# Weighted sums of the last stage in PSUM, a last group of three pieces, and reordered programs

### What does this kernel compute?

```python
def attn(x):                       # x: (2, C, L), layer-normalised
    q = jnp.transpose(x, (2, 0, 1))
    scores = jnp.einsum('lnc,lmc->lnm', q, q) / c ** 0.5
    msg = jnp.einsum('lnm,lmc->lnc', jax.nn.softmax(scores, axis=-1), q)
    return x + jnp.transpose(msg, (1, 2, 0))
def ffn(x):
    base = jnp.einsum('bsd,od->bso', x, W_base) + b_base
    weights = sparsemax(jnp.einsum('bsd,ed->bse', x, W_router) + b_router)
    h = jnp.einsum('bsd,edr->bser', x, lora_A)
    return base + jnp.einsum('bser,bse,ero->bso', h, weights, lora_B)
xn = layernorm(x)                  # over L = 2048
return x + attn(xn) * silu(ffn(xn))
```

### What does the change do?

The weighted sums are no longer written over y in the xo slot but into three PSUM banks in turn (two transpose banks and the bank of the reductions). y and the final result lie in slots that x tiles have left, two groups to a slot, and x_t in the slots of the last five rest tiles; each may start as soon as its own slot is free. The last output group is three pieces of 256, 128 and 128 columns in place of two of 256. `base` can do its high part alone, and the programs of all engines are in another order.

```diff
-    XRING, RESTRING, FRING, GRING, WRING, RAWRING, TPBANKS, ZBANKS, BNRING = 10, 5, 8, 12, 3, 2, 3, 3, 4
+    XRING, RESTRING, GRING, WRING, RAWRING, TPBANKS, ZBANKS, BNRING = 10, 5, 12, 3, 2, 3, 3, 4
+    FRING = 2 * RESTRING
+    SRING = 3
+    FOLDS = [2, 2, 2, 2, 2, 2, 2, 2]
+    LAST = ((0, 256), (256, 128), (384, 128))
-        def final(f):
-            slot = xo[:, f % FRING, :]
-            half = f % FRING % 2 * CH
-            return xr[:, f % FRING // 2, half:half + CH], slot[:, 0:CH], slot[:, CH:2 * CH]
+        def y_tile(f):
+            return 2 * (OWN + 3) + f // 2
+        def y_place(f):
+            half = f % 2 * CH
+            return own_cols(y_tile(f))[:, half:half + CH]
+        def xt_tile(f):
+            return TILES - RESTRING + f % FRING // 2
+        def xt_place(f):
+            half = f % 2 * CH
+            return rest_cols(xt_tile(f))[:, half:half + CH]
+        def s_bank(f):
+            return (tp[tp_index(OWN, 0) % TPBANKS], tp[(tp_index(OWN, 0) + 2) % TPBANKS], red)[f % SRING]
...
             def load_xt(f):
                 if f < FRING:
-                    sp.wait_ge(s_red, PAIRS // 2)
+                    wait_stats(sp, xt_tile(f))
                 else:
-                    sp.wait_ge(s_st[f % FRING], 16 * (f // FRING))
+                    added(sp, f - FRING)
...
             load_own(0)
             load_rest(0)
             load_own(1)
             load_rest(1)
+            load_own(2)
+            load_rest(2)
             load_a(0)
             load_a(1)
+            load_w(0, 0)
             load_b(0)
-            load_w(0, 0)
             load_w(0, 1)
             load_w(1, 0)
-            load_own(2)
             load_w(1, 1)
-            load_rest(2)
...
             def put_together(f):
                 if f == 0:
-                    pool.wait_ge(s_red, PAIRS // 2)
                     pool.wait_ge(s_lo, tp_index(OWN - 1, NQ - 1) + 1)
-                if f == 2:
-                    pool.wait_ge(s_hp, 1)
-                if f >= FRING:
-                    pool.wait_ge(s_st[f % FRING], 16 * (f // FRING))
-                q.tensor_tensor(final(f)[1], yt_hi[:, ob, tokens(tb)], yt_lo[:, ob, tokens(tb)], ALU.add)\
+                wait_own_free(pool, y_tile(f))
+                q.tensor_tensor(y_place(f), yt_hi[:, ob, tokens(tb)], yt_lo[:, ob, tokens(tb)], ALU.add)\
                     .then_inc(s_y, 1)
...
             def other_parts(f):
+                if f >= SRING:
+                    act.wait_ge(s_m, f - SRING + 1)
-                y, parts = entries(final(f)[1]), entries(final(f)[2])
+                y, parts = entries(y_place(f)), entries(s_bank(f)[:, :])
...
             def half_s(f):
-                parts = entries(final(f)[2])
-                for n, y in enumerate(entries(final(f)[1])):
-                    v.scalar_tensor_tensor(out=y, in0=y, scalar=hq[:, n * OB + ob:n * OB + ob + 1], in1=parts[n], op0=ALU.mult,
-                                           op1=ALU.add).then_inc(s_s, 1)
+                parts = entries(s_bank(f)[:, :])
+                for n, y in enumerate(entries(y_place(f))):
+                    v.scalar_tensor_tensor(out=parts[n], in0=y, scalar=hq[:, n * OB + ob:n * OB + ob + 1], in1=parts[n],
+                                           op0=ALU.mult, op1=ALU.add).then_inc(s_s, 1)
             def times_gate(f, half=None):
-                y = final(f)[1][:, cols]
-                v.scalar_tensor_tensor(out=y, in0=y, scalar=2.0 / XS, in1=g[:, f % GRING, cols], op0=ALU.mult,
-                                       op1=ALU.mult).then_inc(s_m, 1)
+                v.scalar_tensor_tensor(out=y_place(f)[:, cols], in0=s_bank(f)[:, cols], scalar=2.0 / XS,
+                                       in1=g[:, f % GRING, cols], op0=ALU.mult, op1=ALU.mult).then_inc(s_m, 1)
...
             transposes(0, 2)
+            transposes(0, 3)
+            transposes(1, 0)
             gram_aug(0)
             gram_aug(1)
-            warm(6)
+            transposes(1, 1)
             total_aug()
...
             hidden(0)
-            base(0, 0, 4, tile=0)
+            base(0, 0, 4, tile=0, part="high")
+            base(0, 4, 16, tile=0, part="high")
+            base(0, 0, 4, tile=0, part="low")
             gram(1, 1)
-            base(0, 4, 16, tile=0)
+            base(0, 4, 16, tile=0, part="low")
...
             lora(9)
-            reduce(6)
-            base(10, 0, 12)
-            total(6)
+            base(10, 0, 12)
+            base(11, 0, 2)
+            base(11, 2, 8)
+            base(11, 8, 16)
+            total(6)
+            reduce(5)
+            reduce(6)
+            total(7)
             base(10, 12, 16)
+            reduce(7)
             lora(10)
-            reduce(7)
-            base(11, 0, 2)
+            lora(11)
             dots()
-            base(11, 2, 8)
-            total(7)
-            base(11, 8, 16)
-            lora(11)
             base(12, 0, 16)
...
             base(15, 0, 16, half=1)
             lora(15, half=1)
+            base(15, 0, 16, half=2)
+            lora(15, half=2)
```

More of the change, by code:

```diff
@@ L194, in build @@
         s_ov = sem("s_ov")
-        s_st = [sem(f"s_st{k}") for k in range(FRING)]
+        s_st = [sem(f"s_st{k}") for k in range(8)]
         def own_cols(t):
@@ L244, in z_bank @@
         def z_bank(f, half=None):
-            return z[f % ZBANKS] if f < GROUPS - 1 or half != 1 else tp[(tp_index(OWN, 0) + 1) % TPBANKS]
+            return z[(f + 1) % ZBANKS] if half == 2 else tp[(tp_index(OWN, 0) + 1) % TPBANKS] if f == GROUPS - 1 and half == 1 else z[f % ZBANKS]
         def half_cols(half):
-            return slice(0, CH) if half is None else slice(half * CH // 2, (half + 1) * CH // 2)
+            return slice(0, CH) if half is None else slice(LAST[half][0], sum(LAST[half]))
         def tokens(tb):
@@ L262, in rstd_count, with fold_count, wait_own_free @@
             return t + 1 if t < OWN else OWN + (t // 2 - OWN_PAIRS) + 1
+        group_of = [r for r, pairs in enumerate(FOLDS) for _ in range(pairs)]
+        pairs_before = [sum(FOLDS[:r]) for r in range(len(FOLDS))]
+        folds_before = [sum(2 * (pairs - 1) for pairs in FOLDS[:r]) for r in range(len(FOLDS))]
+        def fold_count(r, j, n):
+            return folds_before[r] + 2 * (j - 1) + n + 1
+        def wait_own_free(engine, t):
+            r = group_of[t // 2]
+            j = t // 2 - pairs_before[r]
+            if j < FOLDS[r] - 1:
+                engine.wait_ge(s_fold, fold_count(r, j + 1, t % 2))
+            else:
+                engine.wait_ge(s_red, r + 1)
         block = ctx.enter_context(nc.Block())
@@ L306, in load_vectors, with added @@
                 sp.dma_start(br[:, :], b_router.rearrange("(a e) -> a e", a=1).to_broadcast([P, E])).then_inc(s_vec, 16)
+            def added(engine, f, half=None):
+                if f in pool_adds:
+                    engine.wait_ge(s_o, pool_adds.index(f) + 1)
+                else:
+                    engine.wait_ge(s_ov, f - len([k for k in pool_adds if k < f]) + 1 + (half or 0))
             def load_xt(f):
@@ L389, in _ @@
             load_w(5, 1)
+            load_rest(26)
+            load_rest(25)
+            load_own(25)
+            load_own(24)
             load_rest(24)
[L391 to L395, removed]
+            load_rest(28)
+            load_w(6, 0)
             load_own(26)
             load_own(27)
+            load_rest(27)
+            load_own(31)
+            load_own(29)
+            load_rest(29)
@@ L428, in _ @@
+            load_xt(15)
+            store(9)
+            store(3)
+            load_xt(12)
+            store(5)
+            store(4)
+            store(0)
+            store(12)
+            store(8)
+            store(13)
+            store(10)
             store(6)
-            load_xt(12)
-            load_xt(13)
-            load_xt(14)
+            store(14)
             store(7)
-            store(8)
-            store(9)
-            store(10)
+            store(15, 0)
             store(11)
-            load_xt(15)
@@ L438, in _ @@
[L438 to L441, removed]
             store(15, 1)
-            for k in range(FRING):
-                sp.wait_ge(s_st[k], 16 * (len(range(k, GROUPS, FRING)) + (k == (GROUPS - 1) % FRING)))
+            store(15, 2)
+            for k in range(8):
+                sp.wait_ge(s_st[k], 16 * (len(range(k, GROUPS, 8)) + (k == (GROUPS - 1) % 8) * (len(LAST) - 1)))
         @block.gpsimd
@@ L499, in pair_factors, with fold @@
                 factors(2 * p, 2, False)
[L501 to L505, removed]
+            def fold(r, j):
+                p = pairs_before[r] + j
+                for n, ready in enumerate((s_e, s_dsq)):
+                    pool.wait_ge(ready, p + 1)
+                    if j > 1:
+                        pool.wait_ge(s_fold, fold_count(r, j - 1, n))
+                    first, second = own_cols(2 * p - 2 + n), own_cols(2 * p + n)
```

(86 more changed lines are left out.)

335 lines of the change are left out of this document (161 added, 174 removed).

### Where does the old version spend its time?

One profiled execution on the slowest core, in us unless ns is written; L12 is line 12 of the kernel. 1 busy time (PEld: TensorE's weight loads), 2 busy tenths in 40 slices (PEclk: granted clock), 3 DMA queues, 4 the chain that ended last, 5 costly groups with the idle time before them and its releaser, 6 DMA issues.

```text
span 260.3 us, 4518 instructions; the slowest of 8 cores (254.7 to 260.3 us)
## 1 busy us (share of the span) xinstructions
PE 239.1 (92%) x1567; PEld 140.5 (54%) x1567; DVE 225.6 (87%) x380; ACT 169.1 (65%) x290; POOL 137.5 (53%) x227
## 2 busy tenths in 40 slices
PE   0397979999999999998999999999997999999992
PEld 0276978887997554442444443443342444444682
DVE  0689999999899996899889979998757799999996
ACT  1027559697946999679698988539477795311430
POOL 2230036269400762198773298857838697752960
PEclk9999999999999999999999999999999999999998
DMA  5999899996958889996997797999601313576143
GB/s 85 302 249 342 263 217 336 306 262 166 245 140 195 167 168 189 254 329 154 194 233 238 208 287 223 204 226 275 277 0 42 122 40 119 158 249 216 68 161 123
DMA packets 17303, 52.28 MB, mean 201 GB/s; under 512 B 2176, under 2 KB 2688, under 8 KB 17280
## 3 DMA queue, kind: packets, MB, share of 16 engines
q1 hardware_dynamic: 17280, 51.99, 72.4%
HBM read 47.78 MB, written 4.19 MB: 200 GB/s over the span
## 4 chain that ended last, share of the span: by engine, by line
DVE 34%; PE 20%; DMA 18%; issue 9%; ACT 8%; POOL 4%; DVEq 4%; SPq 2%; ACTq 0%; POOLq 0%
DMA xo<-x_nat 18%; DVE xo L1050 10%; DVE bn L877 6%; PE hb L1288 4%; DVE w_lo L944 4%; PE tp L1268 4%; DVE xo L1041 3%; PE z L1392 3%; DVE xo L1039 3%; PE z L1393 3%; PE z L1394 3%; PE hb L1290 2%; ACT junk L640 2%; DVEq L879 2%; DVE xo L1058 2%
## 5 line engine op out<-in xcount | busy, mean ns | idle before, releaser
L1392 PE MATMUL z<-yt_hi,w_hi 128*128 128x512 f16 (+2 forms) x304 | 101.9, 340 | 1.5 <-DVE yt_lo L954 1.2
L1394 PE MATMUL z<-yt_hi,w_lo 128*128 128x512 f16 (+2 forms) x304 | 101.9, 340 | 0.0
L1393 PE MATMUL z<-yt_lo,w_hi 128*128 128x512 f16 (+2 forms) x304 | 101.9, 340 | 0.0
L506 POOL TENSOR_TENSOR xo<-xo 128x1024 f32<-128x1024 f32 x16 | 39.3, 2473 | 29.3 <-DVE xo L1034 17.4
L1392 PEld LDWEIGHTS z<-yt_hi,w_hi 128*128 128x128 f16 x304 | 30.1, 99 | 30.8 <-issue 5.7
L877 DVE BATCH_NORM_STATS2 bn<-xo 128x6 f32<-128x512 f32 x50 | 31.6, 674 | 13.7 <-DMA xo<-x_nat 13.7
L1394 PEld LDWEIGHTS z<-yt_hi,w_lo 128*128 128x128 f16 x304 | 29.7, 98 | 25.4
L1393 PEld LDWEIGHTS z<-yt_lo,w_hi 128*128 128x128 f16 x304 | 29.7, 98 | 23.6
L476 POOL TENSOR_SCALAR ve<-mv 128x2 f32<-128x2 f32 (+1 forms) x20 | 6.2, 311 | 58.0 <-DVE mv L880 45.5
L649 ACT ACTIVATE yt_hi<-tp 128x512 f16<-128x512 f32 x32 | 17.7, 592 | 24.8 <-PE tp L1268 24.7
L877 DVE BATCH_NORM_STATS2 bn<-xr 128x6 f32<-128x512 f32 x50 | 31.8, 678 | 0.0
(11 more groups left out here) (145 smaller groups left out, 399.3 us busy)
## 6 DMA issues: line engine op xcount, KB each, us to landing
xo<-x_nat SPq DMA_DIRECT2D x32, 512.0 KB, 10.0
xr<-x_nat SPq DMA_DIRECT2D x32, 512.0 KB, 10.6
w_raw<-w_t SPq DMA_DIRECT2D x16, 512.0 KB, 14.7
xr<-x_t SPq DMA_DIRECT2D x16, 256.0 KB, 4.4
out_t<-xo SPq DMA_DIRECT2D x15, 256.0 KB, 3.0
g<-a_t SPq DMA_DIRECT2D x2, 512.0 KB, 12.2
b_pre<-lora_b SPq DMA_DIRECT2D x1, 320.0 KB, 8.3
out_t<-xo SPq DMA_DIRECT2D x2, 128.0 KB, 1.9
```

What stands on the lines that cost most here:

```text
L506: q.tensor_tensor(second, second, first, ALU.add).then_inc(s_fold, 1)
L1392: mm(out, w_hi[:, w, ks], yt_hi[:, k, cols], start=(k == 0 and (start == 0 or f == GROUPS - 1)), stop=False)
L1393: mm(out, w_hi[:, w, ks], yt_lo[:, k, cols], start=False, stop=False)
L1394: mm(out, w_lo[:, w, ks], yt_hi[:, k, cols], start=False, stop=False)
```

### What were the times without the change?

| | |
|---|---|
| time, median of 3 | 261.46 us (261.02 to 263.02) |
| span of the profiled execution, slowest core | 260.3 us (cores 254.7 to 260.3) |
| TensorE busy | 239.1 us (92%) |
| VectorE busy | 225.6 us (87%) |
| ScalarE busy | 169.1 us (65%) |
| GpSimd busy | 137.5 us (53%) |
| DMA, mean over the span | 201 GB/s; 215 GB/s in the first 20 us |
| load of half an x tile, issue to landing | 10.0 us (512 KB, median) |
| load of half the adapter matrix a, issue to landing | 12.2 us (512 KB, median) |
| store of half a block, issue to landing | 1.9 us (128 KB, median) |

### What was predicted before the run?

The prediction took the order of small steps around an otherwise full TensorE to bound the kernel. Its terms, -2.0 - 1.0 - 0.6 + 1.0 + 0.3 = -2.3 us, gave 259.2 us, between 256.3 and 263.0 us.

### What happened to the run time?

Run time went up by 1.1%.

The changed kernel is slower: its ratio to the kernel before is 1.0106, 95% interval 1.0069 to 1.0143, about 2.8 us of 262 us. The median of all its 18 runs, 287.88 us, doesn't measure the change: in ten of them cores of a die ran at a lower clock and took over 280 us, two more took over 269 us, and the ratio compares the six that are left, at 264.07 to 265.8 us, with runs of the kernel before that were not so disturbed.

A forecast was written before the change was run, and what follows sets the result against it.

The forecast's parts named there:

- The start: Before the first hidden product: 1 MB of tile 2 queued ahead of the adapter matrices makes it wait, about +1.0 us net.
- The way in which the prediction said it could come out slower: At the start: first products delayed by the full 1 MB transfer, never regained, 263.1 us; slower by over 1% had chance 0.11.
- The waits for low halves: TensorE's 1.2 us of standing behind VectorE's low halves: half of it counted as gained, -0.6 us.
- The reductions: Last reductions go behind eleven groups of base matmuls, so most of TensorE's 2.1 us behind GpSimd's folds goes, -2.0 us.
- The tail: After the last matmuls: backlog of about 0.5 us gone and narrower last piece, about 0.5 us, together -1.0 us.
- Two narrow pieces: Last output group: two pieces of 128 columns cost TensorE perhaps 0.3 us more than one of 256.
- The freed VectorE: Last stage: sums written to PSUM free VectorE by some 10 us, but TensorE ends at about 255.6 us all the same.

### Why was the prediction wrong?

The prediction was 259.2 us, 2.3 us less than before, in a range of 256.3 to 263.0 us. The kernel took 1.06% more, about 2.8 us, and 264.07 to 265.8 us in the runs compared. The mechanisms at the end of the kernel held; the two terms for its first third, a start 1.0 us later and low halves that wait 0.6 us less, failed.

**The main cause** is the new order of the programs up to the completion of the first output group. With that order alone put back to what it was on every engine but GpSimd, and all else as changed, the kernel took 0.9924 of the time of before (0.989 to 0.9958), where the changed kernel itself on the same chip took 1.0115 (1.0071 to 1.0159): 1.9%, or 5.0 us. The order costs in three linked ways. The 1 MB of tile 2 goes ahead of the adapter matrices, and the first adapter product starts at 28.5 us in place of 25.2 (mean of eight cores). VectorE's low halves (the second float16 part of the transposed tiles, which TensorE multiplies) come later, most of all at 50 to 75 us, so that TensorE waits 2.6 and 2.0 us for them on the slowest core, where it waited 1.2 and 0.5 us. The traces show why they come late, though no run put VectorE's order back alone: its new program has statistics of later tiles ahead of them, and on seven of eight cores it stands for the load of such a tile, up to 4.2 us at a time, which it did on no core before. And the granted clock falls to half on five of eight cores, at 20 to 36 us, where TensorE has its early waits.

The start and the low halves each suffice to make the first output group late, as two kernels show, each on another chip than the changed one and beside the kernel before. With only tile 2's loads moved ahead in the otherwise unchanged kernel, the first product came 5.3 us late and the first group as much (85.1 to 90.4 us), and the ratio was 1.0209. With the changed kernel's start put back as it was (up to the first half of the second group, GpSimd excepted), the first product was on time (24.9 us), the first group still 3.1 us late, and the ratio 1.0084 (1.0048 to 1.0121), hardly below the changed kernel's 1.0106. Only with the rest of the order up to the first group put back too did it fall to 0.9924. So mending the late start alone gains little as long as VectorE's order stays. How the 5.0 us divide among start, low halves and clock was not measured one by one; the warm-up matmuls, which also moved, were put back only together with the start.

That the clock goes with the waits is seen in the rows of the timeline. Eight matmuls of the same product, at 2.4 GHz in the kernel before:

```profile
20.89 0.62 PE L1300 MATMUL z<-w_raw 128*128 128x128 bf16 x8
```

and at 1.2 GHz in the changed one, behind a wait of 1.60 us for the adapter matrix:

```profile
21.27 1.14 PE L1345 MATMUL z<-g 128*128 128x128 bf16 x9 [1.60 <-DMA g<-a_t]
...
24.14 1.01 PE L1345 MATMUL z<-w_raw 128*128 128x128 bf16 x8
```

The Trainium skill, page "TensorE: Matmul & The Clock Gate", section "HAM oscillation — how this bites in real kernels", tells of a kernel in which waits for loads send TensorE back to its lower clock, so that the work behind them starts cold. The traces agree: with only tile 2's loads moved ahead, in the otherwise unchanged kernel, TensorE waited 6.2 us for the adapter matrix on the slowest core, and its clock there was 0.50 of full at 20 to 25 us.

**The second cause** is the gates of groups 10 and 11, which ScalarE makes behind the exponentials and three weighted parts. Group 13 waits 1.6 us for one. Moved ahead of the exponentials, they gave 0.93% (0.9924 to 0.9831, the intervals apart) in the kernel with the old order up to the first group, and 0.64% (1.0084 to 1.002, the intervals overlapping) in the one with the old start.

Point by point:

- **The start, put at +1.0 us "since VectorE has other work then": the first step that failed.** The first product came 3.3 us later in the mean and 4.0 us on the slowest core (25.6 to 29.6 us), and the half clock wasn't thought of at all. The way in which the prediction said it could come out slower, a delay by the full transfer of 1 MB, was right for this step; its 4.9 us are more than the 3.3 measured, and near the 5.3 that the two loads cost with nothing else moved. It gave 263.1 us, below the 264.07 to 265.8 measured, since it kept all the gains, and weighed 0.11.
- **The waits for low halves, put at half of 1.2 us gained: the second step that failed.** They grew instead, on the slowest core to 2.6 us of one kind and 2.0 us of another, and with the old start put back the first group still came 3.1 us late behind such waits. A term for an order whose VectorE program wasn't followed had no ground.
- **The reductions, 2.0 us gained.** The mechanism held: the waits are gone. The size was read from one core. With the order of before up to group 0 and the changed order behind it, the stretch from group 0 to group 12 shrank from 134.6 to 133.4 us in the mean of the cores, 1.2 us, not 2.0. The later order also has a wait of its own there, for ScalarE's sum of squares near 204 us, of 2.4 us on one core and 0.9 us on another.
- **The tail, 1.0 us gained.** Right, a little more: from the last matmul's end to the end it was 4.7 us and is 3.3 us, 1.4 us gained. The stores before ended 2.5 us behind VectorE's last step, not 3.
- **Two narrow pieces, +0.3 us.** Right, a little less: on every core the second half group took 5.6 us and its two pieces take 5.7 us.
- **The gate** is missing from the sum. ScalarE's changed program has `gate(10)` and `gate(11)` behind the exponentials and `other_parts(2)`, the exponentials depend on the last reductions, which now come behind the groups up to 11, and a base group waits for the gate of the group three before it; these together point to the wait of 1.6 us.
- **The freed VectorE, 10 us that do not count.** Right: VectorE lost 12 us of busy time, and TensorE set the end all the same. A weighted sum takes 480 ns in the median with its result in PSUM, where it took 954.

The account of the slowest core: 4.0 us later at the first product, 0.4 us shorter from there to the last matmul (229.9 to 229.5 us), 1.4 us shorter in the tail. That is +2.1 us, the difference of the spans (260.3 to 262.4 us).

### What carries over to other kernels?

Where TensorE is full from its first real product on, as in the kernel before, every microsecond by which that product is late stays in the sum: put loads that it waits for at the head of the queue, ahead of loads that only VectorE needs. Then follow the program of the engine that feeds it: here VectorE stood for a load in front of work that had its inputs and that TensorE was waiting for. A new order is to be tested in parts. Here the order up to the first output group cost 5.0 us and hid that the parts behind it (sums in PSUM, reductions behind group 11, narrow last pieces) were worth 0.8%, and 1.7% with the gates where ScalarE reaches them in time. Read all cores, not the slowest alone: TensorE's wait for GpSimd's folds was 2.1 us there and 1.2 us in the mean.

### What did the hardware show unexpectedly?

Between 15 and 75 us the granted clock fell on some cores of each kernel tried whose order made TensorE wait there for more than before, and on none of the kernel before and of the two with its order up to the first output group. In the kernel with tile 2's statistics late TensorE was busy 0.65 of 5 us at 35 to 40 us, and the next 5 us were granted 0.52. With more warm-ups it was busy 2.54 of 5 us at 65 to 70 us, and the next 5 us were granted 0.66. Among the cores of the changed kernel's profiled run, those that kept the clock completed group 0 at 84.5 to 86.2 us, and those that lost it at 89.3 to 91.6 us. Waits and clock are mixed in that difference.

A weighted sum with both large inputs in SBUF took 472 to 1492 ns, median 954, in a stretch in which GpSimd was adding blocks most of the time; with one of them in PSUM it took 473 to 491 ns, median 480, in all 32 cases. The Trainium skill, page "SBUF — State Buffer", section "Who interferes with whom", says that a VectorE instruction with two SBUF inputs contends with a GpSimd instruction that reads SBUF, and that one with a single SBUF input, outside the modes that use both ports, doesn't. These rows agree.
